# Zeros ahead of the first weights, and cross-attention's batches in one sequence

### What is the reference?

```python
q_hk = (hidden_q @ Wq.T).reshape(b, s, H, K)          # hidden_q = layernorm(x)
q_big = einsum('bshk,hkq->bshq', q_hk, w_kc_q)
kv_rope = kv_c * cos[None] + rotate_half(kv_c) * sin[None]
q_r = einsum('bshq,hqr->bhsr', q_big, W_qr)
k_r = einsum('bld,hdr->bhlr', kv_rope, W_kr)
attn = softmax(einsum('bhsr,bhlr->bhsl', q_r, k_r), axis=-1)
ctx_c = einsum('bhsl,bld->bhsd', attn, kv_rope)
out = einsum('bhsd,hkd->bshk', ctx_c, w_kc_kv).reshape(b, s, H * K) @ Wo.T
```

### What does the change do?

In `prepare`, TensorE multiplies tiles of zeros into a PSUM bank of their own: 11 products of 128x512 at the start, once two memsets on VectorE are done, and 8 more ahead of the first m2. The ring shrinks from 8 banks to 7. The loads have another order, so have the steps: statistics of the second half of x stand later, and so do two pairs of transposes. In `cross_attention`, the lag of two batches runs on over the groups: the last two batches of a group get their aT and av in the first two batches of the next group, and only the last group drains at its end. The queries of the next group then stand together.

```diff
-        NB = 8
+        idle_w, idle_x = (ctx.enter_context(nc.sbuf_tensor(f"p_idle_{n}", [P, w], F32R)) for n, w in (("w", P), ("x", BANK)))
+        NB = 7
+        idle_bank = ctx.enter_context(nc.psum_tensor("p_idle_bank", [P, BANK], F32))
...
         steps = keyless(0) + [("m2", 0), ("spread", 0)] + keyless(1) + [("root", 0), ("scale", 0)] + merged(0) + [("m2", 1)] + turns(0, 1)
-        steps += [("spread", 1)] + merged(1) + keyless(2) + [("root", 1)] + turns(2, 3) + [("scale", 1), ("m2", 2)] + turns(4, 5)
-        steps += keyless(3) + merged(2) + [("m2", 3)] + turns(6, 7) + [("krT", 0), ("krT", 1), ("lastT",)] + merged(3)
+        steps += merged(1) + keyless(2) + [("spread", 1)] + turns(2, 3) + [("m2", 2), ("root", 1), ("scale", 1)]
+        steps += keyless(3) + turns(4, 5) + merged(2) + [("m2", 3)] + turns(6, 7) + [("krT", 0), ("krT", 1), ("lastT",)] + merged(3)
...
                 def load_group(g):
                     sp.dma_start(kcq[:, g], kcq_d[g]).then_inc(kcq_in[g], 16)
+                    load_rest(g)
+
+                def load_rest(g):
                     sp.dma_start(wqr[:, g * HG:(g + 1) * HG].rearrange("q h c r -> q h (c r)"), wqr_d[g]).then_inc(wqr_in[g], 16)
                     sp.dma_start(wq[:, g], wq_d[g]).then_inc(wq_in[g], 16)
 
                 load_group(0)
+                sp.dma_start(kcq[:, 1], kcq_d[1]).then_inc(kcq_in[1], 16)
                 sp.dma_start(x[:, 0:NT // 2], x_d[:, 0:NT // 2]).then_inc(x_in[0], 16)
-                load_group(1)
+                load_rest(1)
+                load_group(2)
                 sp.dma_start(x[:, NT // 2:], x_d[:, NT // 2:]).then_inc(x_in[1], 16)
-                load_group(2)
...
                 sp.dma_start(wkr, A["W_kr"].rearrange("h c r -> c h r")).then_inc(wkr_in, 16)
+                load_group(3)
                 sh.load_tables(sp)
                 sh.load_keys(sp, 0, 0)
-                load_group(3)
                 sh.load_keys(sp, 0, 1)
...
+                nc.vector.memset(idle_w[:, :].bitcast(F32), 0.0).then_inc(idle_set, 1)
+                nc.vector.memset(idle_x[:, :].bitcast(F32), 0.0).then_inc(idle_set, 1)
...
+                def keep_busy(count):
+
+                    for _ in range(count):
+                        nc.tensor.matmul(idle_bank[:, :], idle_w[:, :], idle_x[:, :], start=True, stop=True)
+
+                pe.wait_ge(idle_set, 2)
+                keep_busy(11)
                 pe.wait_ge(ident_in, 16)
                 for s in steps:
                     if s not in job:
                         continue
+                    if s == ("m2", 0):
+                        keep_busy(8)
...
             for b in range(GB):
-                if b >= LAG:
-                    steps += probs(i, b - LAG)
+                n = GB * i + b
+                if n >= LAG:
+                    steps += probs(*divmod(n - LAG, GB))
                 steps += [("sc", i, b)]
                 if more and b < SLOTS:
                     steps += [("qr", i + 1, b)]
-                if b >= LAG:
-                    steps += [("av", i, b - LAG)]
+                if n >= LAG:
+                    steps += [("av", *divmod(n - LAG, GB))]
...
-            a, z = GB - LAG, GB - 1
             if more:
-                steps += probs(i, a) + queries(i + 1, 0) + [("qr", i + 1, PAIRS - 2), ("av", i, a)] + queries(i + 1, 1)
-                steps += [("qr", i + 1, PAIRS - 1)] + probs(i, z) + queries(i + 1, 2) + [("av", i, z)] + queries(i + 1, 3)
-            else:
-                steps += probs(i, a) + [("av", i, a)] + probs(i, z) + [("av", i, z)]
+                steps += queries(i + 1, 0) + [("qr", i + 1, PAIRS - 2)] + queries(i + 1, 1) + [("qr", i + 1, PAIRS - 1)]
+                steps += queries(i + 1, 2) + queries(i + 1, 3)
+        for b in range(GB - LAG, GB):
+            steps += probs(SG - 1, b) + [("av", SG - 1, b)]
```

More of the change, by code:

```diff
@@ L165, in prepare @@
         ready, hi_done, free, kcqT_done = sem("ready"), sem("hi"), sem("free"), sem("kcqT_done")
-        xn_done, dve_chain, last_done = (sem(n) for n in ("xn_done", "dve_chain", "last_done"))
+        xn_done, dve_chain, last_done, idle_set = (sem(n) for n in ("xn_done", "dve_chain", "last_done", "idle_set"))
         def keyless(g):
@@ L442, in queries @@
             return [("qp", i, jj, e) for jj in quads for e in range(2)]
-        def late_ranks(i):
-            return queries(i, 0) + [("qr", i, PAIRS - 2), ("qr", i, PAIRS - 1)] + queries(i, 1)
         def keys(i, k):
```

### What did one profiled run look like?

One profiled execution on the slowest core, in us unless ns is written; L12 is line 12 of the kernel. 1 busy time (PEld: TensorE's weight loads), 2 busy tenths in 40 slices (PEclk: granted clock), 3 DMA queues, 4 the chain that ended last, 5 costly groups with the idle time before them and its releaser, 6 DMA issues. The chain is left out here.

```text
span 1135.0 us, 15725 instructions
## 1 busy us (share of the span) xinstructions
PE 1025.6 (90%) x5747; PEld 859.0 (76%) x5748; DVE 602.9 (53%) x1022; ACT 387.8 (34%) x734; POOL 335.0 (30%) x256
## 2 busy tenths in 40 slices
PE   7999999986699969999999987667999999999995
PEld 7988888875468857878787876656888888888884
DVE  2647787885543334473736466441266545557361
ACT  2346666664232121120202111331255425344240
POOL 0238685842010000000000000342254552556261
PEclk9999999999799988999999999568999999999999
DMA  9413433323742131101011001932156653666200
GB/s 331 127 38 84 108 92 107 99 69 105 280 162 87 37 121 47 39 27 37 22 47 38 1 1 31 390 120 107 40 180 209 204 193 117 207 224 233 84 23 15
DMA packets 76148, 127.23 MB, mean 112 GB/s; under 512 B 12375, under 2 KB 25399, under 8 KB 75072
## 3 DMA queue, kind: packets, MB, share of 16 engines
q1 hardware_dynamic: 70176, 111.84, 29.7%
q0 software_dynamic: 4880, 12.59, 3.4%
q10 hardware_dynamic: 1040, 2.10, 0.5%
HBM read 112.03 MB, written 17.89 MB: 114 GB/s over the span
## 5 line engine op out<-in xcount | busy, mean ns | idle before, releaser
L64 PE MATMUL f_up<-f_w_hi,f_xT_lo 128*128 128x512 f32 x320 | 129.5, 405 | 1.4 <-DVE f_xT_lo L59 1.4
L66 PE MATMUL f_up<-f_w_hi,f_xT_hi 128*128 128x512 f32 x320 | 125.8, 393 | 0.0
L65 PE MATMUL f_up<-f_w_lo,f_xT_hi 128*128 128x512 f32 x320 | 125.6, 392 | 0.0
L1231 POOL TENSOR_TENSOR f_w_lo<-f_raw,f_w_hi 128x2048 fp32r<-128x2048 f32 x19 | 101.5, 5368 | 56.4 <-ACT f_w_hi L1329 56.4
L1329 ACT CAST f_w_hi<-f_raw 128x2048 fp32r<-128x2048 f32 x48 | 91.8, 1916 | 35.4 <-PE f_up L66 18.4
L1231 DVE TENSOR_TENSOR f_w_lo<-f_raw,f_w_hi 128x1024 fp32r<-128x1024 f32 (+1 forms) x57 | 99.8, 1781 | 3.1 <-issue 1.9
L954 POOL COPY s_v<-s_v_all 128x1024 f32<-128x1024 f32 x4 | 4.2, 1042 | 322.1 <-PE s_ring L66 322.1
L597 ACT ACTIVATE x_attn<-x_score,x_negmax 128x257 f32<-128x257 f32 x128 | 59.0, 475 | 49.5 <-DVE x_negmax L625 49.4
L59 DVE TENSOR_TENSOR f_hT_lo<-f_hT,f_hT_hi 128x512 fp32r<-128x512 f32 x40 | 27.6, 691 | 90.1 <-ACT f_hT_hi L1343 90.1
L1343 ACT CAST f_hT_hi<-f_hT 128x512 fp32r<-128x512 f32 x40 | 23.5, 587 | 140.5 <-PE f_hT L1577 140.5
L64 PEld LDWEIGHTS f_up<-f_w_hi,f_xT_lo 128*128 128x128 f32 x320 | 60.8, 190 | 13.2 <-DVE f_xT_lo L59 1.8
(11 more groups left out here) (281 smaller groups left out, 2533.2 us busy)
## 6 DMA issues: line engine op xcount, KB each, us to landing
f_raw<-in_w SPq DMA_DIRECT2D x32, 1024.0 KB, 5.0
f_raw<-in_ffn_wo SPq DMA_DIRECT2D x16, 1024.0 KB, 7.6
x_end_all<-last_key_weights SPq DMA_DIRECT2D x32, 256.0 KB, 3.4
o_raw<-ctx_out SPq DMA_DIRECT2D x8, 1024.0 KB, 4.8
ctx_out<-ctx_tile SPq DMA_DIRECT2D x22, 256.0 KB, 3.9
p_wq<-in_Wq SPq DMA_DIRECT2D x4, 1024.0 KB, 10.1
x_raw<-in_ctx SPq DMA_DIRECT2D x32, 128.0 KB, 3.2
o_wo<-in_Wo SPq DMA_DIRECT2D x4, 1024.0 KB, 10.0
```

The lines of the kernel that those rows point to most:

```text
L64: nc.tensor.matmul(out, lhs_lo, rhs_hi, start=first, stop=False)
L65: nc.tensor.matmul(out, lhs_hi, rhs_lo, start=False, stop=False)
L66: return nc.tensor.matmul(out, lhs_hi, rhs_hi, start=False, stop=last)
L1231: return engine.tensor_tensor(w_lo[:, p, at], raw[:, p, at], w_hi[:, p, at].bitcast(F32), ALU.subtract)
```

### How fast was the old version?

| what | value |
|---|---|
| median of 3 runs | 1131.13 us (1125.72 to 1134.39) |
| profiled execution, its own time | 1136.73 us |
| its span | 1135.0 us |
| TensorE matmul busy | 1025.6 us (90%) |
| VectorE busy | 602.9 us (53%) |
| ScalarE busy | 387.8 us (34%) |
| GpSimd busy | 335.0 us (30%) |
| mean granted clock of TensorE | 0.954 |

### What did the forecast say?

TensorE was taken as busy almost without a break in the preparation, and 22 to 24 of every 25 us in cross-attention. 1131 - 10 (preparation) - 4 (cross-attention) = 1117 us, range 1107 to 1127 us.

### Did it help?

About level: a run takes 0.47% less time than it did.

The changed kernel took 1125.49 us (median of 20 runs, 1121.98 to 1131.57), the kernel before 1129.41 us beside it (20 runs, 1125.72 to 1139.04). The ratio is 0.9953 with a 95% interval of 0.9938 to 0.9968: some 5 us faster, under 1%; the two medians differ by 3.9 us. The profiled execution took 1126.15 us.

What follows compares the result with a forecast made beforehand.

Steps and rivals of the forecast that it cites:

- the preparation's 10 us: Preparation, up to about 59 us: zeros and new order end it at 49 us, 10 us gained, all reaching the end.
- 49 instead of 59: End of the preparation in us: 46 from work at full clock from near 10 us, plus 3 of waits.
- If the clock is up when the weights land: Preparation: zeros fill the 6.5 us wait for first weights; at full clock the work takes 36 us, ending at 46 us.
- the strongest counter-case: Zeros do not lift the clock and cost 6 us, crowded group boundaries cost 5 us: 1142 us; no separate chance given.
- I add 3 us of waits: Preparation: last weight group lands near 37 us with some 10 us of work behind it, so 3 us of waits.
- I count 4 us gained net: Cross-attention: batches carried over group boundaries fill some TensorE waits, query evictions stand without work between them; 4 us net gain.
- One sum of the forecast: Cross-attention: TensorE's waits between 75 and 232 us were said to sum to under 8 us.
- The feared crowding of query evictions: Cross-attention's group boundaries: eight query evictions without work between them; crowded boundaries cost 5 us in the slower case.

### Why was the prediction wrong in size and right in direction?

The forecast was 1117 us, 14 us gained: 10 from the preparation and 4 from cross-attention. Measured were 1125.49 us against 1129.41 us, a ratio of 0.9953 [0.9938, 0.9968]. **The main cause: the gain is cross-attention's, and the preparation's 10 us did not come.** Beside the same executions of the kernel before, the new preparation put in alone gave a ratio of 0.9989 [0.9965, 1.0013], about 1 us and not told from zero, and the new cross-attention put in alone 0.9966 [0.9941, 0.9991], about 4 us; together that is about what the whole change gains. On another chip the whole change gave 0.9948 [0.9923, 0.9972] and cross-attention alone 0.9949 [0.9927, 0.9972]. That 1125.49 us lies inside the stated range of 1107 to 1127 us is due to the width of the range: the larger of its two terms is missing.

**The step that failed: the preparation's 10 us, "49 instead of 59".** The forecast took the half speed up to about 40 us, seen in one trace of the kernel before, for the kernel's habit, and counted its gain from the 59 us at which the preparation ended there. The half speed was real in that trace, but its length belonged to that one execution. A second trace of the unchanged kernel had its m2 products (those with W_qr) at 2.86 us, not 5.35, from 9.75 us on, and began cross-attention at 53.5 us, not 60.8. Of six traces without zeros, the products were at full speed by 10 us in one, near 17 us in four, and at 40 us in one. Four traces with the old preparation started cross-attention at 53.5 to 60.8 us, 56.7 on average, and five with the new one (two of them without zeros) at 52.4 to 56.4, 54.2 on average: some 2.5 us, where 10 were forecast. The profiled execution, at 1136.73 us, was 5.6 us over the median of its own runs then known and 7.3 over the later one, so the term was sized on a draw near the slow end. The Trainium skill, "TensorE: Matmul & The Clock Gate", Part 1, says that the number of slow products at a start varies from run to run, with 6, 11 and 14 as its example. These traces agree that it varies, and show far more: 12 slow ones in the second trace of the unchanged kernel, 156 in the first.

**"If the clock is up when the weights land": right, and worth nothing that could be measured as built.** With zeros the first m2 takes 2.79 us instead of 5.35, so the strongest counter-case, zeros that do not lift the clock, did not happen. But taking the 19 zero products out of the changed kernel left its time as it was: a median of 1128.46 us against 1128.49 us on one chip (ratios to before 0.9950 and 0.9948), though some 2 us could hide in the spread of the ten executions of each. The traces show where their lead goes. The last group's w_kc_q transposes start at 33.36 us with zeros, after a wait of 2.58 us for the load, and at 32.95 us without zeros, with no wait. After the wait the transposes run at half speed, twelve in 2.56 us against 1.56. The m1 products (those with Wq) behind them start at 36.3 to 37.3 us in four traces with zeros and at 36.4 and 36.5 us in two without: nothing of the lead is left. The kernel before meets the same limit when its clock rises early: its second trace waited 3.01 us for the last of these weights. In the trace with the new preparation alone the wait of 2.0 us is put down to VectorE's split of a tile, which frees a PSUM bank, and not to the load; the smaller ring of banks was not tested by itself.

**"I add 3 us of waits": under-counted, and one wait was overlooked.** TensorE waits 5.1 us in the changed kernel's preparation once it has its first weights (2.58, 1.65 and 0.84). The reordered loads bring the rotary tables and keys after the last weights. GpSimd's rotary products thereby move from some 33 to 41 us, where they ran in the kernel before, to between 38 and 47 us, and meet VectorE's rotation of the last key. Its four instructions, 0.86 us in the kernel before, take 4.1 to 5.7 us in all five traces that have the new order and the old place of the rotation. TensorE waits 1.6 to 2.7 us for them. In three of those five traces the last m1 products behind that wait took 6.1 to 7.1 us instead of 3.76. Moving only that rotation to an idle place of VectorE, at 34.7 us, brought it back to 0.86 us and removed the wait, and cross-attention started at 50.1 us, where five traces had 52.4 to 56.4. So this collision held back a gain of the preparation. The ratio to before went to 0.9904 [0.9867, 0.9940], from three executions, and this interval overlaps that of the whole change. How much the zeros are worth once the collision is gone was not tried.

The kernel before has such a collision too, in some executions. With cross-attention alone changed, and so the old preparation, one trace had VectorE's normalization under way when GpSimd's products began at 32.59 us: an instruction of 0.16 us took 2.25 us, and TensorE waited 7.0 us. In the second trace of the kernel before the same chain was done by 33 us and lost nothing.

**"I count 4 us gained net" in cross-attention: right for the stretch itself.** From its first product to the first of the context projection, three traces of the old order took 230.3 to 232.1 us, seven of the new one 226.5 to 228.8; the means are 231.2 and 227.6, 3.7 us apart before rounding. How much of it reaches the end is less sure: from the first product to the end of the execution the same traces average 1075.4 and 1073.3 us, 2.1 apart, while the timed ratios of cross-attention alone, 0.9966 and 0.9949, stand for 3.9 and 5.8 us. One sum of the forecast is slightly off here: TensorE's waits between 75 and 232 us come to 8.1 us, not under 8. The waits of TensorE in the second trace of the kernel before (line, releaser: total us, times, longest), up to its last products with probabilities:

```profile
PE x_score L64 <- DVE x_qp_lo L59: 2.7, 4, 0.7
...
PE x_ring L706 <- POOL x_attn L566: 1.4, 4, 0.9
```

with the window of the same stretch (length, busy PE, PEld, DVE, ACT, POOL, clock, DMA share, GB/s):

```profile
53.40:273.00 219.60, 199.01 (x1470) 175.68 (x1471) 162.22 (x335) 137.29 (x409) 136.60 (x118) 0.99 0.33 89
```

and in the second trace with cross-attention alone changed:

```profile
PE x_ring L659 <- DVE x_qp_lo L59: 2.0, 2, 1.8
...
PE x_ring L702 <- DVE x_qp_lo L59: 1.0, 3, 0.3
...
PE x_score L64 <- DVE x_qp_lo L59: 0.6, 1, 0.6
```

```profile
54.10:271.10 217.00, 198.36 (x1470) 176.76 (x1471) 161.18 (x335) 137.65 (x409) 136.66 (x118) 0.98 0.33 90
```

The scores' waits for split queries fall from 2.7 to 0.6 us, since the carried transposes now stand ahead of them, with 1.0 us of their own; the waits for normalized probabilities, 1.4 us, are gone. Against that, the query products' own waits for split queries (L663, now L659) rise from 0.2 to 2.0 us in this trace. All of TensorE's waits sum to 20.9 us before and 19.5 us here, and the length less the busy time falls by 2.0 us (20.6 to 18.6). The rest of the 3.7 us was not traced to single waits. The feared crowding of query evictions at the group boundaries did not cost more than was gained.

What stays open: why single executions spread over 5 to 14 us in kernels with and without zeros. In all ten traces the time after cross-attention's first product lies between 1072.2 and 1075.9 us, while its start lies between 50.1 and 60.8 us, so most of what the traces differ by arises before it. The late rise of the clock and the two collisions are parts of it that the traces show; what sets the moment at which the clock rises in one execution was not tried.

### What carries over to other kernels?

Compare the profiled execution's own time with the spread of the runs before sizing a term on it: a stretch that is slow only in that execution is not there to be won. An engine made faster ahead of a full DMA queue gains only what the next load allows, and may lose clock in the wait: here TensorE's lead of 2.6 us was gone at the last weights. When loads are reordered, follow each engine that they release: here GpSimd's products came some 6 us later and landed on VectorE's.

### What did the runs show of the hardware?

- The granted clock was printed as 1.00 from 10 to 40 us in the first trace, while every product there took nearly twice as long as later (5.35 against 2.84 us, 6.93 against 3.68). At the start of a trace durations tell more than that column. In the changed kernel the column does show the fall after the 2.58 us wait: 0.83 between 30 and 40 us.
- VectorE's operations on two tiles in SBUF were held up while GpSimd's products ran: in the changed kernel one addition of 32x128 took 2.33 us, ending at 46.92 us, just after GpSimd's last product ended at 46.78, and 0.28 us where GpSimd was idle. The Trainium skill, "SBUF — State Buffer", section "SBUF: two separate sides", says that a VectorE operation with two SBUF inputs and a GpSimd operation that reads SBUF share a pair of ports, which one holds for its whole instruction while the other is blocked. This case's traces agree: that addition lasts about as long as the GpSimd product beside it (2.33 and 2.36 us).
- VectorE's normalization, which has one tile in SBUF and two scalars per partition as inputs, was held up as well: a tile of 128x512 took 2.69 us beside a GpSimd product (at 38.57 us, with the new preparation alone) and 0.54 us without one.
- VectorE's subtractions with one operand in a PSUM bank, 0.69 us each, kept their duration beside GpSimd's products (at 39.85 and 41.64 us in the changed kernel).
